# First layer's experts on tokens grouped by expert, for both sequences at once

### What does this kernel compute?

```python
x = L0_attn_hidden_states                      # (16, 256, 128)
xn = _layernorm(x)
x = x + L0_attn(xn) + L0_ffn(xn)
xn = _layernorm(x)
x = x + L1_attn(xn) + L1_ffn(xn)               # L1_ffn: its own attention, then top-2 of 8 experts with gelu

def L0_ffn(x):
    n = layer_norm(x, g1, be1)
    x = x + n + (n @ mix_w + mix_b)
    n = layer_norm(x, g2, be2)
    probs = softmax(n.reshape(-1, D) @ router_w)
    topw, topi = top_k(probs, 2)
    combine = sum(one_hot(topi, E) * topw[..., None], axis=1)
    h = silu(einsum('td,edf->tef', n, w1) + b1)
    y = einsum('tef,efd->ted', h, w2) + b2
    return x + einsum('te,ted->td', combine, y)
```

### Which lines change?

The first layer's experts work on blocks of 128 places. VectorE and TensorE count, for all 512 tokens of the core, how many tokens each expert has and give every token two places, one for each chosen expert; each expert begins a new block, so 15 blocks hold any outcome. GpSimd writes the normalized rows of the tokens to their places in HBM with 8 indirect transfers of 128 rows (`scatter`). SyncE brings the blocks back, TensorE turns them, and for each block GpSimd fetches the weights of its expert as 128 rows of 1,028 floats (`fetch`, 15 times, into 5 buffers). TensorE computes `own_up` and `own_down` for each block, SyncE stores the result, and when all 15 are stored GpSimd gathers for each tile of 128 tokens its two results (`gather`, 8 times) and VectorE adds them by their shares (`combine`). The first layer's weights are no longer loaded ahead; they lie in HBM in rows. The second layer's experts stay dense (`up.0` to `up.31` now name those). All orders are changed. Shown are the new sizes, the order of TensorE around the blocks and of GpSimd, and the new functions; `...` marks what is left out.

```diff
+TILES = B * T
+CHOICES = 2
+BLOCKS = (CHOICES * TILES * P - E) // P + E
+ROW = F + FT * D + FT
+HELD = 5
+TURNED = 8
+X_GROUP = 4
+LAST_SUM = {0: "combine", 1: "add_o"}
...
@@ tensor order, from the first own_up @@
+        turn_max.9 turn_slots.0 turn_max.10 turn_slots.1 own_up.0 turn_slots.2 subtract.9 turn_slots.3 subtract.10
+        own_up.1 spread.15 scores.22 scores.23 o.0 scores.24 own_down.0 own_up.2 turn_slots.4 turn_max.11 own_down.1
+        own_up.3 scores.25 subtract.11 own_down.2 own_up.4 turn_slots.5 scores.26 own_down.3 own_up.5 turn_max.12
+        scores.27 turn_slots.6 own_up.6 own_down.4 own_down.5 subtract.12 own_up.7 turn_max.13 values.4 own_up.8
+        own_down.6 turn_slots.7 own_down.7 own_up.9 subtract.13 scores.28 own_down.8 own_up.10 turn_values.4
+        own_down.9 own_up.11 scores.29 own_up.12 own_down.10 own_down.11 own_up.13 own_down.12 own_up.14 turn_max.14
+        scores.30 own_down.13 scores.31 own_down.14 turn_max.15 subtract.14 values.5 subtract.15 fill.1 turn_values.5
+        values.6 turn_values.6 values.7 fill.4 turn_x.2 qk.2 turn_values.7 fill.2 qk.3 v.2 most.0 most.1 turn_ao.1
+        most.2 most.3 v.3 most.4 most.5 most.6 most.7 o.1 most.8 most.9 turn_most.2 most.10 most.11 score.0 most.12
+        score.1 score.2 most.13 most.14 values.8 score.3 most.15 fill.5 score.4 score.5 turn_most.3 values.9 score.6
+        turn_values.8 score.7 values.10 turn_x.3 turn_values.9 score.8 score.9 values.11 v.4 turn_values.10 score.10
...
@@ gpsimd order @@
+        copy_wk.0 root.0 root.1 spread_copy.0 far.0 gain_n1.0 root.2 mask.0 before.0 mask.1 root.3 shift.0 shift.1
+        root.4 mask.2 shift.2 gain_n1.1 shift.3 root.5 mask.3 shift.4 shift.5 shift.6 mask.4 mask.5 scatter.0
+        scatter.1 scatter.2 scatter.3 scatter.4 shift.7 scatter.5 shift.8 scatter.6 scatter.7 fetch.0 fetch.1 fetch.2
+        fetch.3 shift.9 shift.10 mask.6 fetch.4 clear.2 mask.7 fetch.5 shift.11 fetch.6 fetch.7 place.0 fetch.8
+        shift.12 fetch.9 shift.13 fetch.10 fetch.11 fetch.12 fetch.13 fetch.14 shift.14 shift.15 gather.0 gather.1
+        gather.2 gather.3 gather.4 root.6 gather.5 clear.3 gather.6 gather.7 root.7 clear.4 root.8 gain_hid.2 clear.5
+        root.9 gain_hid.3 root.10 root.11
...
@@ sync @@
+            load(sp, slots_cleared, x_slots.rearrange("(n p) d -> p n d", p=P),
+                 nothing[:, :].unsqueeze(1).broadcast_to((P, BLOCKS, D)))
+            def load_slots(n):
+                blocks = slice(n * X_GROUP, min((n + 1) * X_GROUP, BLOCKS))
+                if n == 0:
+                    sp.wait_ge(scattered, 16 * CHOICES * TILES)
+                sp.dma_start(slots[:, blocks, :], x_slots.rearrange("(n p) d -> p n d", p=P)[:, blocks, :]
+                             ).then_inc(slots_loaded[n], 16)
+            def put_y(i):
+                sp.wait_ge(y_out.sem, y_out.at(i, 1))
+                sp.dma_start(y_slots[i * P:(i + 1) * P, :], slots[:, i, :]).then_inc(y_stored, 16)
...
@@ scalar @@
+            def take_slots(n):
+                act.wait_ge(slots_turned.sem, slots_turned.at(n, 1))
+                count = min(2, BLOCKS - 2 * n)
+                g, add = (gains[:, GAINS.index(x):GAINS.index(x) + 1] for x in GAINS[2:4])
+                act.activation(slotsT[:, 2 * n % TURNED:2 * n % TURNED + count, :],
+                               small[:, 0:count * P].rearrange("p (n s) -> p n s", n=count), ACT.Identity, scale=g, bias=add
+                               ).then_inc(slotsT_out.sem, 1)
+                act.wait_ge(slotsT_out.sem, slotsT_out.at(n, 1))
+                act.sem_inc(small_read, 1)
+            def own_hidden(i):
+                act.wait_ge(own_up.sem, own_up.at(i, 1))
+                if i >= 2:
+                    act.wait_ge(own_silu.sem, own_silu.at(i - 2, 1))
+                z = half_up[:, i % 2, :, :].rearrange("p a l -> p (a l)")
+                for ft in range(FT):
+                    at = slice(F + FT * D + ft, F + FT * D + ft + 1)
+                    last = act.activation(z[:, ft * P:(ft + 1) * P], up_bank[:, ft * P:(ft + 1) * P], ACT.Identity,
+                                          bias=own_w[:, i % HELD, at])
+                last.then_inc(own_z.sem, 1)
+            def own_tanhs(i):
+                act.wait_ge(own_z.sem, own_z.at(i, 1))
+                act.activation(tanh_up[:, i % 2, :, :], half_up[:, i % 2, :, :], ACT.Tanh, scale=0.5).then_inc(own_tanh.sem, 1)
+            def take_y(i):
+                act.wait_ge(own_down.sem, own_down.at(i, 1))
+                act.activation(slots[:, i, :], down_out[i % 2][:, 0:D], ACT.Copy).then_inc(y_out.sem, 1)
+                act.wait_ge(y_out.sem, y_out.at(i, 1))
+                act.sem_inc((even_read, odd_read)[i % 2], 1)
...
@@ gpsimd @@
+            def scatter(n):
+                choice, tile = divmod(n, TILES)
+                if n == 0:
+                    pool.wait_ge(slots_cleared, counts[slots_cleared])
+                    pool.wait_ge(places_known.sem, 1)
+                pool.indirect_dma_start(x_slots, bass.IndirectOffsetOnAxis(ap=places[:, choice, tile:tile + 1], axis=0),
+                                        n1[:, tile // T, tile % T, :], None).then_inc(scattered, 16)
+            def fetch(i):
+                if i == 0:
+                    pool.wait_ge(experts_known.sem, 1)
+                if i >= HELD:
+                    pool.wait_ge(own_down.sem, own_down.at(i - HELD, 1))
+                pool.indirect_dma_start(own_w[:, i % HELD, :], None, a["L0_ffn_rows"],
+                                        bass.IndirectOffsetOnAxis(ap=expert_rows[:, i:i + 1], axis=0)
+                                        ).then_inc(own_loaded[i % HELD], 16)
+            def gather(n):
+                tile, choice = divmod(n, CHOICES)
+                if n == 0:
+                    pool.wait_ge(y_stored, 16 * BLOCKS)
+                pool.indirect_dma_start(slots[:, n, :], None, y_slots,
+                                        bass.IndirectOffsetOnAxis(ap=places[:, choice, tile:tile + 1], axis=0)
+                                        ).then_inc(gathered[tile // T], 16)
...
@@ tensor @@
+            def count_tokens():
+                open_bank(small_read)
+                def count_into(lhs, tiles_, at, start, stop):
+                    return pe.matmul(small[:, at * E:(at + tiles_.stop - tiles_.start) * E], lhs[:, :],
+                                     chosen[:, tiles_, :].rearrange("p t e -> p (t e)"), start=start, stop=stop,
+                                     skip_group_check=True)
+                count_into(before, slice(0, TILES), 0, True, False)
+                count_into(ones, slice(TILES - 1, TILES), TILES, False, False)
+                for n in range(1, TILES):
+                    last = count_into(ones, slice(0, TILES - n), n, False, n == TILES - 1)
+                    last = count_into(ones, slice(TILES - 1 - n, TILES - n), TILES, False, n == TILES - 1)
+                last.then_inc(counted.sem, 1)
+            def turn_slots(n):
+                open_bank(small_read)
+                if n * 2 % X_GROUP == 0:
+                    pe.wait_ge(slots_loaded[n * 2 // X_GROUP], 16)
+                for k in range(min(2, BLOCKS - 2 * n)):
+                    last = pe.transpose(small[:, k * P:(k + 1) * P], slots[:, 2 * n + k, :], eye)
+                last.then_inc(slots_turned.sem, 1)
+            def own_ups(i):
+                pe.wait_ge(own_loaded[i % HELD], 16 * (i // HELD + 1))
+                pe.wait_ge(slotsT_out.sem, slotsT_out.at(i // 2, 1))
+                if i == 0:
+                    pe.wait_ge(k_split.sem, k_split.at(0, 2))
+                else:
+                    pe.wait_ge(own_z.sem, own_z.at(i - 1, 1))
+                for ft in range(FT):
+                    last = pe.matmul(up_bank[:, ft * P:(ft + 1) * P], own_w[:, i % HELD, ft * P:(ft + 1) * P],
+                                     slotsT[:, i % TURNED, :], start=True, stop=True)
+                last.then_inc(own_up.sem, 1)
+            def own_downs(i):
+                pe.wait_ge(own_silu.sem, own_silu.at(i, 1))
+                (free_down_bank, free_value_bank)[i % 2]()
+                open_bank((even_read, odd_read)[i % 2])
+                for ft in range(FT):
+                    last = pe.matmul(down_out[i % 2][:, 0:D], hT[:, i % HIDDEN, ft, 0:P],
+                                     own_w[:, i % HELD, F + ft * D:F + (ft + 1) * D], start=ft == 0, stop=ft == FT - 1)
+                last.then_inc(own_down.sem, 1)
...
@@ vector @@
+            def route():
+                v.wait_ge(counted.sem, 1)
+                here = small[:, 0:(TILES + 1) * E].rearrange("p (t e) -> p t e", e=E)
+                total = here[:, TILES, :]
+                link(v.tensor_tensor(steps[:, :, :], total.unsqueeze(2).broadcast_to((P, E, TILES)),
+                                     const[:, STEPS:STEPS + TILES].unsqueeze(1).broadcast_to((P, E, TILES)), ALU.is_gt))
```

(129 more changed lines are left out.)

238 lines of the change are left out of this document (128 added, 110 removed).

### What does the profiler show before the change?

The page is one execution under the profiler, slowest core; times in us unless marked ns, Lnnn a source line. Parts: engine busy times, 40 slices in busy tenths (PEclk is TensorE's granted clock), DMA queues, the critical chain, the costliest instruction groups (busy, mean ns, idle before and its releaser), DMA issues.

```text
span 277.7 us, 6304 instructions; the slowest of 8 cores (273.8 to 277.7 us)
## 1 busy us (share of the span) xinstructions
PE 258.2 (93%) x2387; PEld 217.2 (78%) x2387; DVE 188.6 (68%) x474; ACT 158.3 (57%) x309; POOL 62.2 (22%) x70
## 2 busy tenths in 40 slices
PE   5696989999999989899999999999999999999992
PEld 4475878988988889768887876778788777989992
DVE  2589988997877668698999954468887213164224
ACT  2230358463652664668337767994234999993440
POOL 6384153441543323341000001310000003001000
PEclk9889799999999999999999999999999999999997
DMA  4999797000000000056100000243300000000000
GB/s 98 226 274 269 177 292 235 1 4 1 0 2 2 0 2 0 2 167 175 40 2 19 2 19 2 78 117 99 90 4 20 21 2 2 2 0 20 2 0 19
DMA packets 15117, 17.28 MB, mean 62 GB/s; under 512 B 2080, under 2 KB 10672, under 8 KB 15088
## 3 DMA queue, kind: packets, MB, share of 16 engines
q1 hardware_dynamic: 14288, 16.50, 21.5%
q10 hardware_dynamic: 800, 0.39, 0.5%
HBM read 14.00 MB, written 2.36 MB: 59 GB/s over the span
## 4 chain that ended last, share of the span: by engine, by line
PE 76%; DVE 10%; ACT 4%; DMA 3%; issue 3%; POOL 2%; ACTq 1%; DVEq 0%; POOLq 0%
PE up_bank L1074 13%; PE down_bank L1093 10%; PE value_bank L1093 9%; PE score L1074 6%; PE value_bank L992 5%; PE score L925 5%; PE small L857 3%; PE score L1026 3%; DMA wv<-in_L_attn_Wv 3%; PE score L1040 3%; PE value_bank L985 2%; PE score L912 2%; DVE pm L1285 2%; PE small L849 2%; PE score L966 2%
## 5 line engine op out<-in xcount | busy, mean ns | idle before, releaser
L602 ACT ACTIVATE probs<-score 128x1024 f32<-128x1024 f32 x48 | 47.8, 1025 | 15.8 <-PE score L966 11.6
L1074 PE MATMUL up_bank<-hidT,w 128*128 128x256 f32 x176 | 46.9, 389 | 1.2 <-ACT half_up L577 0.8
L724 POOL TENSOR_TENSOR rstd<-ve,half 128x2 f32<-128x2 f32 x12 | 8.6, 720 | 147.5 <-DVE ve L1225 147.4
L577 ACT ACTIVATE half_up<-up_bank,half_b 128x256 f32<-128x256 f32 x64 | 27.0, 476 | 24.2 <-PE up_bank L1074 21.9
L1325 DVE TENSOR_REDUCE most<-score 128x4 f32<-128x1024 f32 x32 | 38.1, 1222 | 3.7 <-PE score L1026 2.3
L1074 PEld LDWEIGHTS up_bank<-hidT,w 128*128 128x128 f32 x176 | 30.2, 190 | 6.8 <-ACT half_up L577 2.2
L1093 PE MATMUL down_bank<-w,hT 128*128 128x128 f32 x256 | 32.9, 277 | 0.0
L1093 PE MATMUL value_bank<-w,hT 128*128 128x128 f32 x256 | 32.8, 277 | 0.0
L1093 PEld LDWEIGHTS down_bank<-w,hT 128*128 128x128 f32 x256 | 31.1, 192 | 1.5 <-issue 0.2
L1093 PEld LDWEIGHTS value_bank<-w,hT 128*128 128x128 f32 x256 | 30.9, 192 | 1.1
L1406 DVE SCALAR_TENSOR_TENSOR hT<-tanh_up,half_up 128x512 f32<-128x512 f32 x32 | 22.7, 715 | 3.8 <-ACT tanh_up L585 2.9
(11 more groups left out here) (173 smaller groups left out, 412.1 us busy)
## 6 DMA issues: line engine op xcount, KB each, us to landing
w<-in_L_ffn_w SPq DMA_DIRECT2D x2, 1024.0 KB, 11.1
w<-in_L_ffn_We SPq DMA_DIRECT2D x2, 1024.0 KB, 11.2
by_head<-halves SPq DMA_DIRECT2D x8, 256.0 KB, 2.6
ks<-by_head SPq DMA_DIRECT2D x12, 128.0 KB, 2.8
qs<-by_head SPq DMA_DIRECT2D x12, 128.0 KB, 2.9
qs<-mostT SPq DMA_DIRECT2D x4, 128.0 KB, 2.7
rows<-in_rows SPq DMA_DIRECT2D x1, 448.0 KB, 5.2
rows<-in_rows SPq DMA_DIRECT2D x1, 320.0 KB, 8.1
```

The source lines that it names most:

```text
L577: last = act.activation(half_up[:, i % 2, ft % 2, :], src, ACT.Identity, scale=0.5, bias=half_b1[:, at])
L602: act.activation(probs[:, x % KEPT, :], src[:, :], ACT.Exp, scale=SCALE).then_inc(probs_ready.sem, 1)
L1074: last = pe.matmul(hidden_bank(i)[:, (ft % 2) * L:(ft % 2 + 1) * L], w1[:, layer_of(f), e, ft * P:(ft + 1) * P], hidT[:, f % B, :], start= ...
```

### How long did it take before?

| | |
|---|---|
| time, median of 3 (lowest to highest) | 279.8 us (279.67 to 281.43) |
| profiled execution: span of the slowest core | 277.7 us |
| spans of the 8 cores | 273.8 to 277.7 us |
| TensorE matmul (PE) busy | 258.2 us (93%) |
| TensorE weight load (PEld) busy | 217.2 us (78%) |
| VectorE (DVE) busy | 188.6 us (68%) |
| ScalarE (ACT) busy | 158.3 us (57%) |
| GpSimd (POOL) busy | 62.2 us (22%), 70 instructions |
| HBM read / written by the core | 14.00 / 2.36 MB |

### Faster or slower?

Change in run time: +20.4%.

| | before | after |
|---|---|---|
| time, median | 279.7 us | 336.8 us (335.9 to 338.0) |
| ratio, 95% interval | | 1.204 (1.200 to 1.209) |
| profiled execution, slowest core | 277.7 us | 333.9 us |
| TensorE busy | 258.2 us | 275.8 us |
| mean granted clock, median of the cores of each die | 0.986, 0.986 | 0.841, 0.847 |

Some executions of any of these kernels run some per cent longer with one die at a lower clock; the medians take them in and the ratios leave them out, which matters only for the kernel with its layers in a row (313.6 us with the one such execution, 313.0 without it).

A forecast was written before the change was run, and what follows sets the result against it. It took TensorE to bound the kernel where the change acts: 279.8 us, less 30 us shed by TensorE, plus 23 us given back as waiting, made 273 us, with a range of 260 to 291.

The forecast's parts named there:

- TensorE bounds the kernel where the change acts: From 130 to 150 us TensorE, busy for all 20.00 us, was taken as the limit; VectorE was busy for 19.17.
- TensorE sheds 30 us: First-layer experts: about 66 us of dense products go; blocks' products add 31 us, turning and counting an estimated 5.
- 9 us of waiting: Last block to first query product: 15 us of steps against some 6 us of score and value work left over.
- 6 for head copies: Second layer's start: head copies through HBM take two landings in a row, 2.8 us each, with nothing dense beside them.
- 8 beside the maxima: First two second-layer attentions: 16 maxima take VectorE 20 us while TensorE has about 12 us of work.
- The 15 us from the last block to the first query product: Store and landing about 2.7 us, four row gathers 6, then four sums, norm with root and a turn 6.
- What a block costs: In the fifteen blocks: eight 128-column products each, 240 records at 0.129 us, 31 us on TensorE.
- The strongest way to the other side: Weight fetches one at a time, 5.5 us each, 82 us for 15, ending near 295 us; slower by over 1%: 0.29.

### Why was the prediction wrong?

The prediction was 273 us, faster; measured were 336.8 us, slower by 20%. The main cause of the loss: the second layer of sequence 0 no longer starts beside first-layer work but waits for the experts of both sequences. These could begin only at 104.0 us and then took 56 us, with attention of sequence 1 between them. So the second layer's first query product slipped from 115.8 to 177.0 us, and what follows it is about as long in both kernels (161.9 and 156.9 us). That such a wait costs tens of us by itself is shown in the kernel before: with all steps of the first layer put ahead of all steps of the second, dense experts and all, the time went from 279.7 to 313.0 us.

Step by step:

- *TensorE bounds the kernel where the change acts, since it is busy for 20.00 of 20 us.* Wrong, and the step on which the rest stood. With all first-layer expert products of the kernel before cut to a sliver the time stayed at 279.4 us (ratio 1.000, 0.9955 to 1.0043). The same row had VectorE busy for 19.17 of 20 us. With the products gone VectorE was as busy as before (19.20), and the chain of waits lay on it alone from 128.2 to 150 us; ahead of that it went from engine to engine. TensorE's row was full because products had been laid into the gaps of that work.
- *TensorE sheds 30 us, and that is gained.* The count may stand (the blocks' products kept TensorE busy for 36.3 us at a clock of 0.77, where 31 were counted), but its worth was nought. TensorE's busy time even rose, from 258.2 to 275.8 us, as the granted clock lay at 0.74 up to the first block and at 0.50 in the start of the second layer. That clock was not counted either.
- *The second layer starts behind all blocks: 9 us of waiting, 6 for head copies, 8 beside the maxima, 23 in all.* As idle time of TensorE this was near: 7 us from the last block to the first query product (17 less 10.05 busy) and 11 in the 30 us behind it (30 less 18.93), 18 in all. The 15 us from the last block to the first query product measured 17 (160.0 to 177.0); the head copies took 10.5 us from the first issue to the last landing on the chain (179.7 to 190.2), where 6 were counted, and 3.2 of these are SyncE's issuing of copies one by one. What was missed is the time of the last block itself, which was put at nothing: the blocks were taken to fit under the work that TensorE had anyway.
- *When the blocks could begin was not counted.* The first needs the gates and places of both sequences, and its products started at 104.0 us (102.5 with no row transfers at all). By then the first layer's attention was already 14 us behind, its ninth exponential starting at 97.6 us, before at 83.9. Neither the row transfers nor the clock explains most of it: without the transfers it started at 96.4, and on a core whose clock was 0.88 from 40 to 98 us, where the slowest core had 0.70, at 96.4 too. The cause of this part stays open.
- *What a block costs was counted as TensorE's eight products, about 2.1 us.* The 15 blocks took 56 us, 3.7 each, of which TensorE's part for the blocks is 36.3 us, 2.4 each; most of the rest is attention of sequence 1, which stands between them. Leaving out seven blocks gave back 19 us, 2.7 each. A wait that was not counted adds to it on cores at full clock: one bank holds the up products, ScalarE takes it out in four instructions, 1.14 us in a row, and only then may the next products begin. One instruction of 0.60 us in their place gave back 7.0 us, 3.6 of them seen on a core that had the same clock in both kernels.
- *The strongest way to the other side: fetches of weights one at a time, about 295 us.* (From its own terms, 82 us beside 55, it comes to 273 + 27 = 300.) Not what happened: a fetch landed in 5.2 us in the median, near the 5.5 assumed, but they overlapped, and no idle time of TensorE ended with one. The other transfers, of rows, cost 10.5 us together (326.3 us without them, at a somewhat higher clock).

The parts do not add up to 57 us one by one. Order alone cost 33 us with dense experts; that it is 33 of the 57 in the changed kernel too is argued and not shown, since there the first layer's attention ends late as well (last exponential at about 164 us, against 124.8 with the order alone changed). Of the grouped path's own costs the row transfers and the slow taking-out were each measured by themselves. What the lower clock is worth was not separated: two cores of one execution, at 1.00 and 0.77 in the blocks, ended 8.5 us apart, and the run with idle products added (359.3 us) raised the clock and stood in the way at once.

### What carries over to other kernels?

A full row of an engine in a tuned kernel is no proof that the engine bounds it: take its work out, keep everyone else's, and see whether the end moves; and look at the engine whose row is nearly as full. Before joining two independent streams to save work, look for the chain that one stream starts while the other still computes; its length, not the work saved, is what the join is weighed against. A stage with one buffer between two engines cannot run faster than the sum of their times.

### What did the runs show that was not expected?

- With nearly all first-layer expert products removed (half of 131.6 us of busy time), TensorE's busy time fell by 17 us only, from 258.2 to 241.0: the products that were left ran at a mean clock of 0.89 in place of 0.99, and the end stayed where it was to within 0.5%.
- An indirect transfer of 128 rows keeps GpSimd for 0.96 us and the next begins 0.30 us later, 1.26 us from one to the next, as well for 512-byte rows as for 4,112-byte ones.
- The loads of the row blocks, 256 KB each, landed 11.2 us after their issue in the median; they were issued from 96.8 to 98.3 us, and four fetches of 0.53 MB each from 95.8 to 99.6. On the chain of waits they stand with 9.18 us, yet leaving out all row transfers brought the first block only 1.5 us forward and the end 10.5 us.

```profile
97.19 9.18 DMA slots<-x_slots
...
slots<-x_slots SPq DMA_DIRECT2D x3, 256.0 KB, 11.2
```
